# A twelfth table looked up by matmul in the first supertile, in storage that the half-time table takes over

## The diff under test

Table 16 (EXTRA, 1250 rows), gathered before, is looked up by one-hot matmuls in the first supertile and gathered in the others. It uses ten more chunks of the storage for high and low parts that the half-time table used; in the first supertile the half-time table is split into that storage after the extra lookup. Raw, the extra table is staged where the half-time table was, and the half-time table in the first of the staging places. The extra rows of tiles 2 and 3 are kept in the buffer of the second hidden layer until their tile comes up. Two groups of transposes of the first tile stand between the extra lookup and the half lookup. The semaphore counts of the chunks follow.

```diff
 HALF = 18
-COLD = [f for f in range(NF) if f not in HOT and f != HALF] + [HALF]
+
+
+EXTRA = 16
+COLD = [f for f in range(NF) if f not in HOT + [HALF, EXTRA]] + [EXTRA, HALF]
 SLOTS = COLD + HOT
 NH, NC = len(HOT), len(COLD)
-TABLES = HOT + [HALF]
+TABLES = HOT + [EXTRA, HALF]
 NT = len(TABLES)
 
 
 CR = 125
 CHUNKS = [TABLE_ROWS[f] // CR for f in TABLES]
-FROM = [sum(CHUNKS[:h]) for h in range(NT + 1)]
+FROM = [sum(CHUNKS[:h]) for h in range(NH + 1)] + [sum(CHUNKS[:NH])]
...
-PLACE = [h % NB for h in range(NH)] + [3]
+PLACE = [h % NB for h in range(NH)] + [3, 0]
...
+def gathers(n):
+    return AT_EXTRA if n == 0 else NC - 1 if n < NHALF else NC
...
         eT = sb("eT", [P, 2, P // 2, NF + NH, 2])
-        table_hi = sb("table_hi", [CR, FROM[NT], P], f32r)
-        table_lo = sb("table_lo", [CR, FROM[NT], P], f32r)
+        table_hi = sb("table_hi", [CR, NCH + NX, P], f32r)
+        table_lo = sb("table_lo", [CR, NCH + NX, P], f32r)
...
-                for h in range(NI, NH):
+                for h in range(NI, NH + 1 if first else NH):
                     if first:
                         sp.wait_ge(lo_ready, splits(BEFORE[h]))
                         load_table(sp, h)
-                    wait(onehot_ready, NCH * n + FROM[h - NI + 1])
+                    wait(onehot_ready, chunks_of(n) + FROM[h - NI + 1])
                     load_hot_ids(n, h)
                 if first:
-                    sp.wait_ge(lo_ready, splits(BEFORE[NH]))
-                    load_table(sp, NH)
+                    sp.wait_ge(lo_ready, splits(BEFORE[NH + 1]))
+                    load_table(sp, NH + 1)
                     load_weights()
                 if not final:
-                    wait(onehot_ready, NCH * (n + 1))
+                    wait(onehot_ready, chunks_of(n + 1))
...
-                for f in range(NC if gathered(n) else NC - 1):
+                for f in range(gathers(n)):
...
+            def extra_onehots():
+                dve.wait_ge(hot_ids_ready[NH % NI], 16 * (ids_uses(0, NH) + 1))
+                for k in range(NX):
+                    dve.wait_ge(onehot_used, NCH + k - NO + 1)
+                    row = row_number[0:CR, KINDS.index(NX), k:k + 1]
+                    dve.tensor_scalar(onehot[:, k % NO, :], hot_ids[NH % NI][0:CR, :], row, None, ALU.is_equal)\
+                       .then_inc(onehot_ready, 1)
+
 
             def half_onehots(n, c, pairs):
                 dve.wait_ge(half_ids_ready, 16 * (n + 1))
                 for j in pairs:
-                    if c == 0 and j < NO:
-                        dve.wait_ge(onehot_used, NCH * n + NCH - NO + j + 1)
+                    if c == 0 and n == 0 and j == 0:
+                        dve.wait_ge(onehot_used, chunks_of(1))
...
                     split_low(NH)
-                if not gathered(n):
+                    extra_onehots()
+                    half_onehots(n, 0, range(NO // 2))
+                    split_low(NH + 1)
+                    half_onehots(n, 0, range(NO // 2, NX // 2))
+                elif not gathered(n):
                     half_onehots(n, 0, range(NX // 2))
...
             def split_high(h, part=0):
                 a, b = part_of(h, part)
+                if h == NH + 1:
+                    act.wait_ge(onehot_used, chunks_of(1))
                 act.wait_ge(raw_ready[h] if h else first_ready[part], 32)
                 high = act.copy(in_table(table_hi, h, part), staging[h][:, a:b])
...
+            def extra_out():
+                act.copy(eT[:, :, :, AT_EXTRA, :], ps_hot[0][:, 0:2 * P].rearrange("d (i q b) -> d i q b", i=2, b=2))
+                act.copy(h2[:, :, :], ps_hot[0][:, 2 * P:4 * P].rearrange("d (i s) -> d i s", i=2))\
+                   .then_inc(extra_read, 1)
+
+            def extra_to_tile(t):
+                act.wait_ge(dot_done, NB_DOT * (t - 1))
+                act.copy(eT[:, t % 2, :, column0(t) + AT_EXTRA, :],
+                         h2[:, t % 2, :].rearrange("d (q b) -> d q b", b=2)).then_inc(extra_ready, 1)
...
+                if first:
+                    split_high(NH + 1)
+                    extra_out()
                 if not gathered(n):
                     half_out(n, 0)
                 for t in range(ST):
...
+                    if first and t >= 2:
+                        extra_to_tile(t)
                     for g in own:
...
+            def extra_lookup():
+                pe.wait_ge(hot_read[0], hot_uses(0, NH))
+                pe.wait_ge(lo_ready, splits(NH))
+                for k in range(NX):
+                    pe.wait_ge(onehot_ready, NCH + k + 1)
+                    of = onehot[:, k % NO, :]
+                    pe.matmul(ps_hot[0][:, :], table_hi[:, NCH + k, :], of, start=(k == 0), stop=False)
+                    pe.matmul(ps_hot[0][:, :], table_lo[:, NCH + k, :], of, start=False, stop=(k == NX - 1))\
+                      .then_inc(onehot_used, 1)
+
+
             def half_lookup(n, c, first):
                 if c == 0:
                     pe.wait_ge(hot_read[0], hot_uses(n, NH))
                     if first:
-                        pe.wait_ge(lo_ready, splits(NH))
+                        pe.wait_ge(extra_read, 1)
+                        pe.wait_ge(lo_ready, splits(NH + 1))
                 else:
                     pe.wait_ge(dot_read[0], 2 * tile(n, 1) + 1)
...
+                    if first and t < 2:
+                        pe.wait_ge(extra_read, 1)
+                    elif first:
+                        pe.wait_ge(extra_ready, t - 1)
...
                 lookups(n, first)
+                if first:
+                    extra_lookup()
+                    for g in range(2):
+                        transposes(n, 0, g)
                 if not gathered(n):
                     half_lookup(n, 0, first)
...
-                        transposes(n, t, g)
+                        if not (first and t == 0 and g < 2):
+                            transposes(n, t, g)
```

More of the change, by code:

```diff
@@ L73 @@
 PART_ROWS = [TG * BACK, NC - 1 - TG * BACK]
+AT_EXTRA = NC - 2
 NR = 3
@@ L101, in within_reach @@
     for k in range(NS * ST):
-        for f in range(NC if k // ST >= NHALF else NC - 1):
+        for f in range(gathers(k // ST)):
             begun.setdefault((k, f // TG), step)
@@ L110, in within_reach @@
             step += 1 if n else FIRST_CHUNK
+            chunks.append(step)
+        for c in range(0 if n else NX):
+            step += 1
             chunks.append(step)
@@ L219, in dlrm_tower @@
         half_read = sem("half_read")
+        extra_read = sem("extra_read")
+        extra_ready = sem("extra_ready")
         hot_read = [sem(f"hot_read{i}") for i in range(2)]
@@ L273, in landed @@
         def landed(n, part):
-            return 16 * (PART_ROWS[part] * (n + 1) + part * gathered_before(n + 1))
+            return 16 * (PART_ROWS[part] * (n + 1) + part * (gathered_before(n + 1) - 1))
         def groups(n):
@@ L298, in ids_uses @@
         def ids_uses(n, h):
-            return len(range(h % NI, NH, NI)) * n + h // NI
+            return len(range(h % NI, NH, NI)) * n + h // NI + (1 if n and h % NI == NH % NI else 0)
         def chunks(h):
@@ L317, in in_table, with chunks_of @@
             a, b = part_of(h, part)
-            return table[:, FROM[h] + a:FROM[h] + b]
+            at = min(FROM[h], NCH)
+            return table[:, at + a:at + b]
+        def chunks_of(n):
+            return NCH * n + (NX if n else 0)
         def halves(n, c):
@@ L327, in dlrm_tower, with group @@
         LAST = [(NS - 1, t) for t in range(ST)]
-        def group(g):
-            return range(TG * g, min(TG * g + TG, NC))
+        def group(n, g):
+            return range(TG * g, min(TG * g + TG, gathers(n)))
         def load_table(engine, h, part=0):
@@ L368, in load_half_ids @@
             def load_half_ids(n):
-                ids = x["hot_ids"][NH:NH + 1, bass.ds(n * (ST * P), ST * P)].rearrange("a s -> (a s)")
+                ids = x["hot_ids"][NH + 1:NH + 2, bass.ds(n * (ST * P), ST * P)].rearrange("a s -> (a s)")
                 sp.dma_start(half_ids[:, :], ids.partition_broadcast(P)).then_inc(half_ids_ready, 16)
@@ L491, in half_onehots @@
                 for j in pairs:
-                    if c == 0 and j < NO:
-                        dve.wait_ge(onehot_used, NCH * n + NCH - NO + j + 1)
+                    if c == 0 and n == 0 and j == 0:
+                        dve.wait_ge(onehot_used, chunks_of(1))
+                    elif c == 0 and n and j < NO:
+                        dve.wait_ge(onehot_used, chunks_of(n) + NCH - NO + j + 1)
                     elif j >= NO:
                         dve.wait_ge(half_onehot_used, halves(n, c) + 2 * (j - NO + 1))
-                    elif j == 0:
+                    elif c and j == 0:
                         dve.wait_ge(half_onehot_used, halves(n, c))
@@ L499, in half_onehots @@
                         k = 2 * j + b
-                        row = row_number[0:CR, KINDS.index(CHUNKS[NH]), k:k + 1]
```

(11 more changed lines are left out.)

## What the kernel has to compute

```python
e = jnp.stack([tbl_0[ids[:, 0]], ..., tbl_26[ids[:, 26]]], axis=1)      # (2048, 27, 128)
dot = jnp.einsum('bnd,bmd->bnm', e, e)
z = dot.reshape(2048, 27 * 27)[:, idx]                                  # the pairs i < j
h = jnp.concatenate([z, dense_ctx], axis=1)                             # (2048, 351 + 16)
h = jnp.maximum(h @ W_top1 + b_top1, 0.0)
h = jnp.maximum(h @ W_top2 + b_top2, 0.0)
y = h @ W_top3
```

## Baseline

| what | value |
|---|---|
| time, median of 3 runs | 377.65 us (376.38 to 381.5) |
| the profiled execution's own time | 376.66 us |
| its span | 374.9 us |
| PE busy | 342.8 us (91%) |
| POOL busy | 265.3 us (71%) |
| DVE busy | 214.6 us (57%) |
| ACT busy | 107.6 us (29%) |
| POOL gathers, L474 | 264 of 1001 ns, 264.4 us; idle before them 84.0 us, of which issue 69.2 us |
| chain that ended last, by engine | PE 65%, DMA 13%, DVE 6%, issue 5%, POOL 5%, ACT 3% |

### One profiled run, no edit

How to read it: one execution, slowest core, us unless ns; L and a number is a source line. 1 busy time by engine, 2 the same in 40 slices (tenths; PEclk the granted TensorE clock), 3 DMA queues, 4 the chain that set the end, 5 groups by cost and what they waited for, 6 DMA issues and landing times.

```text
span 374.9 us, 9238 instructions
## 1 busy us (share of the span) xinstructions
PE 342.8 (91%) x3768; PEld 298.2 (80%) x3768; DVE 214.6 (57%) x460; ACT 107.6 (29%) x200; POOL 265.3 (71%) x272
## 2 busy tenths in 40 slices
PE   2779789788999999999999999999999999989996
PEld 2556567677977889999987889989987889979885
DVE  2799798441299995252288994212298994212200
ACT  2556451322221212323312112333312122333222
POOL 5777777777778777777777777776777777777200
PEclk9999899999999999999999999999999999999999
DMA  7999924566757412356456712255556522344330
GB/s 200 266 234 234 227 73 109 143 135 140 155 112 176 124 48 52 68 132 134 106 129 142 176 48 52 67 133 133 119 113 151 157 49 56 75 103 103 77 55 21
DMA packets 71138, 45.24 MB, mean 121 GB/s; under 512 B 53100, under 2 KB 59628, under 8 KB 71096
## 3 DMA queue, kind: packets, MB, share of 16 engines
q1 hardware_dynamic: 60578, 25.80, 31.4%
q0 software_dynamic: 8448, 17.32, 18.7%
q10 hardware_dynamic: 2070, 1.53, 1.7%
HBM read 38.75 MB, written 5.87 MB: 119 GB/s over the span
## 4 chain that ended last, share of the span: by engine, by line
PE 65%; DMA 13%; DVE 6%; issue 5%; POOL 5%; ACT 3%; SPq 2%; ACTq 1%; POOLq 0%
PE ps_hot L707 14%; PE ps_hot L709 13%; PE ps_tr_h L764 8%; PE ps_hot L751 7%; PE ps_tr_h L735 6%; PE ps_dot_h L751 6%; DVE onehot L519 5%; POOL rows L474 5%; PE ps_dot_h L786 5%; DMA hot_ids<-in_hot_ids 3%; DMA w<-in_tbl 3%; DMA dots<-in_tbl 3%; PE ps_hot L724 2%; PE ps_dot_h L807 1%; PE ps_hot L725 1%
## 5 line engine op out<-in xcount | busy, mean ns | idle before, releaser
L474 POOL DMA_INDIRECT rows<-in_tbl,cold_ids x264 | 264.4, 1001 | 84.0 <-issue 69.2
L707 PE MATMUL ps_hot<-onehot,table_hi 125*128 125x512 f32 x336 | 134.2, 399 | 19.4 <-DVE onehot L519 15.6
L519 DVE TENSOR_SCALAR onehot<-hot_ids,row_number 125x512 fp32r<-125x512 int32 x336 | 146.6, 489 | 7.8 <-DMA hot_ids<-in_hot_ids 3.8
L709 PE MATMUL ps_hot<-onehot,table_lo 125*128 125x512 f32 x336 | 132.6, 395 | 0.0
L707 PEld LDWEIGHTS ps_hot<-onehot,table_hi 125*128 125x128 f32 x336 | 64.2, 191 | 38.1 <-issue 16.3
L709 PEld LDWEIGHTS ps_hot<-onehot,table_lo 125*128 125x128 f32 x336 | 64.2, 191 | 12.9
L535 DVE COPY eT<-ps_tr_h 128x512 f32<-128x512 f32 (+1 forms) x36 | 23.3, 647 | 61.9 <-PE ps_tr_h L735 58.9
L625 ACT COPY eT<-ps_hot 128x512 f32<-128x512 f32 x40 | 26.5, 662 | 107.0 <-PE ps_hot L709 107.0
L764 PE MATMUL ps_tr_h<-zT,w 128*128 128x128 f32 x360 | 49.2, 275 | 3.7 <-issue 3.7
L764 PEld LDWEIGHTS ps_tr_h<-zT,w 128*128 128x128 f32 x360 | 44.3, 191 | 4.6 <-issue 4.5
L735 PE MATMUL ps_tr_h<-ident,rows 128*128 128x128 f32 x264 | 40.8, 276 | 0.9 <-ACT eT L617 0.7
(11 more groups left out here) (45 smaller groups left out, 145.7 us busy)
## 6 DMA issues: line engine op xcount, KB each, us to landing
hot_ids<-in_hot_ids SPq DMA_DIRECT2D x40, 256.0 KB
dots_scratch<-dots SPq DMA_DIRECT2D x62, 87.8 KB
rows<-in_tbl,cold_ids POOLq DMA_INDIRECT x264, 2.8
zT<-dots_scratch SPq DMA_DIRECT2D x47, 58.5 KB
w<-in_tbl SPq DMA_DIRECT2D x3, 448.0 KB
dots<-in_tbl SPq DMA_DIRECT2D x2, 560.0 KB
dots<-in_tbl SPq DMA_DIRECT2D x2, 448.0 KB
w<-in_tbl SPq DMA_DIRECT2D x1, 560.0 KB
```

The costliest lines, as they stand in the source:

```text
L474: pool.indirect_dma_start(out=rows[k % NR][:, f, :], out_offset=None, in_=x["cold"][f][:, :], in_offset=bass.IndirectOffsetOnAxis(ap=cold_ ...
L519: dve.tensor_scalar(onehot[:, c % NO, :], hot_ids[h % NI][0:CR, :], row, None, ALU.is_equal).then_inc(onehot_ready, 1)
L707: pe.matmul(ps_hot[h % 2][:, :], table_hi[:, c, :], onehot[:, c % NO, :], start=(c == FROM[h]), stop=False)
L709: pe.matmul(ps_hot[h % 2][:, :], table_lo[:, c, :], onehot[:, c % NO, :], start=False, stop=(c == FROM[h + 1] - 1)).then_inc(onehot_used, 1)
```

## A guess before measuring

The prediction took TensorE to set the pace, with the gathers' chain ending together with it. Lookup 4.9 plus split 3.9, less 0.5, 0.5 and 0.8, gave 7.0 us lost: 384.6 us, range 378.5 to 389.0 us.

## On the chip

Run time went up by 3.0%.

The changed kernel takes 389.6 us (median of ten runs, 386.62 to 395.03) against 377.36 us before. The ratio is 1.030, with a 95% interval of 1.0252 to 1.0348: slower by about 3%. The profiled execution took 389.99 us, its span is 387.9 us (before 374.9).

The account below looks back on a forecast made before the run.

Parts of the forecast that it names:

- TensorE sets the end, and four gathers less only give slack: Whole kernel: TensorE sets the pace, so about 5.0 us of gathers taken off GpSimd ends up as slack.
- gathers on the path: End of the chain from 320 us: gathers bound it, 5.0 us come off, 372.7 us; faster by over 2% given 0.04.
- The lookup costs 4.6 to 4.9 us: First supertile: ten added chunks of lookup, paced by VectorE's one-hots, cost TensorE's chain 4.6 to 4.9 us.
- The two credits of 0.5 us: First supertile: four transposes fewer on TensorE, and two transposed groups moved ahead into the split, each save about 0.5 us.
- The split in series costs 3.9 us: After the extra lookup: ScalarE's copies and VectorE's subtraction for the half-time table run in series, adding 3.9 us.
- The half lookup gets 0.8 us shorter: Half-time table's lookup: four of its ten one-hots are made early, saving about 0.8 us.
- Nothing downstream absorbs the delay: Behind the added work: no later wait of TensorE would absorb the 7.0 us loss.

## Review

### Why the prediction had the direction and missed the size

The forecast was 384.6 us, from a loss of 7.0 us. The change costs 12.2 us by the medians (377.36 to 389.6), at the upper end of the range of 378.5 to 389.0 us: the ratio of 1.030 puts the 377.65 us that the forecast started from at 389.0 us, and the median lies 0.6 us above that. A change within 2% had been given the larger chance, 0.55, and slower by over 2% only 0.41. That the outcome lies so near the range's edge owes nothing to the mechanism: about half of the loss, the clock's, was not in the sum.

**The main cause.** Two things make most of the loss, of about the same weight. The first is the extra lookup, right on TensorE's chain: with it alone, and no second split of the half-time table, the kernel took 383.97 us, 1.48% over the kernel before (about 5.6 us; by the interval 2.9 to 8.3). The second is TensorE's clock. The split, held until the lookup has left the storage, leaves TensorE idle for 3.3 us, after which the profile shows a granted clock of 0.50, half of full speed, until about 82 us and again a low one from 106 to 110 us. With useless matmuls in TensorE's idle stretches, and all the work of the change, the kernel took 382.99 us at a mean clock of 0.995 to 0.996; that is 6.6 us under the changed kernel's median, or 7.3 us by the ratios (1.030 less 1.0106, of 377.4 us). The profiles show much the same. From the first matmul behind the first supertile's ten lookups to the second supertile's first lookup, one execution each, it takes 42.9 us before, 48.4 us with the extra lookup alone, 50.5 us with all the work and TensorE's idle stretches filled, and 56.9 us in the changed kernel: 5.5 us for the lookup, 2.1 us for the split behind it, and 6.4 us for the clock.

Point by point:

- *TensorE sets the end, and four gathers less only give slack:* held. With the four gathers left out and nothing in their place the kernel took 378.47 us, a ratio of 1.0025 (0.9985 to 1.0065), where gathers on the path would have brought it to 372.4 us.
- *The lookup costs 4.6 to 4.9 us:* its ten chunks took 4.8 us in the trace. The two credits of 0.5 us, for four transposes less and for transposes moved ahead into the split, are not seen: with the lookup alone the kernel lost 5.6 us, though its interval is too wide to exclude them. In that kernel TensorE waits 2.69 us at the fourth tile's first layer, where it waited 1.49 us before. The layer reads products that come back through memory, and we take the wait for that; this is argued from the program, as the profile names no releaser.
- *The split in series costs 3.9 us:* it took 3.9 us in the chain (1.26, 1.14 and 1.50 us), and 0.25 us more until the first matmul. How much of that reaches the end is less clear: with the clock kept up, the whole change cost 1.06% (1.8 to 6.2 us by the interval), no more than the lookup alone.
- *The half lookup gets 0.8 us shorter:* this step failed. It got 1.5 us longer (4.6 us, before 3.1), since it ran at half clock (with idle TensorE time filled, its matmuls and the first tile's products ran at a clock of 1.00). The sum had no term for the clock at all: the first tile's products took 5.6 us instead of 3.5, and the wait of 2.46 us with the slow stretch behind it added another 2.5 us by the second dense layer of the fourth tile.
- *Nothing downstream absorbs the delay:* held. From the second supertile's first lookup to the end it is 271.0 us before and 270.5 us after. Within the first supertile 1.25 us were made up, between the first tile's products and the fourth tile's transposes.

The forecast counted the hole as idle time only. The trace of the kernel before already holds such a stretch: after 2.15 us of waiting TensorE's matmuls follow each other at 0.43 us, and from 47.60 us on at 0.23 us; the granted clock is 0.54 and 0.61 on average from 44 to 46 and from 46 to 48 us.

```profile
44.11 0.72 PE L707 MATMUL ps_hot<-onehot,table_hi 125*128 125x512 f32 x1 [2.15 <-ACT eT L625]
44.63 0.63 PE L709 MATMUL ps_hot<-onehot,table_lo 125*128 125x512 f32 x1
...
47.60 0.39 PE L707 MATMUL ps_hot<-onehot,table_hi 125*128 125x512 f32 x1
```

The Trainium skill has the missing term, in TensorE: Matmul & The Clock Gate, section HAM oscillation — how this bites in real kernels: a wait in which TensorE idles throttles it again, so that the next stretch starts at the low clock. The trace agrees, with 0.50 right behind the idle 3.3 us; there it is a wait for DMA, here one for ScalarE and VectorE. It does not happen behind every wait: with the extra lookup alone, 2.69 us of idling left the clock at 1.00.

Not settled: a kernel with the same hole, made by holding back the half-time table's split, but with no extra lookup, had a low clock in and behind it for some 7 us in its profile, and there the stretch up to the second supertile's first lookup was 5.6 us longer, but over all runs it lost only about 1 us (ratio 1.0025, 0.9982 to 1.0068). So the hole by itself is not shown to cost its 4 us, and in the times, the shares of the hole's length and of the lookup in what is left with the clock kept up (1.06%) are not told apart.

### What to carry to other kernels

When a change makes TensorE wait for other engines, price the wait twice: its length, and the matmuls behind it at half clock, read from rows at either level (here 3.5 us of products became 5.6 us). A table that takes over another one's storage puts its own preparation on the path, even if that preparation ran unseen before. Taking work off an engine that ends together with another gains nothing when the work is put on the other one.

### What the runs showed of the hardware

TensorE's low clock lasted far longer than the idle time that came before it: after 3.3 us of idling, with transposes just ahead, the granted clock was 0.50 for some 13 us, although TensorE had work in most of them; it came back only some 4.7 us into the first tile's products. In the kernel with the hole alone, the clock was low for some 7 us: the last 2 us of an idle stretch of 4.04 us and 4.8 us of work behind it, the half lookup and transposes close together. The Trainium skill, TensorE: Matmul & The Clock Gate, section Part 1: The HAM clock gate (the "warmup" mystery), says that "the default state is throttled, and activity releases the throttle"; the windows agree, as 26 matmuls of no use kept the granted clock at 1.00 in the same stretch and made the kernel 6.6 us faster than without them.

Idle stretches of much the same length are followed by a low clock in one execution and not in another. In the kernel before, 2.20 us of idling ahead of 20.59 us left the clock at 1.00, and 2.15 us ahead of 44.11 us was followed by a low clock until 47.6 us; in the changed kernel 2.40 us ahead of 20.27 us was followed by one, and with the lookup alone 2.69 us ahead of 96.67 us was not. These are single executions, and what decides it is not shown.

The mean clock differs from run to run of one kernel: the changed kernel's timed runs have mean clocks from 0.965 (395.03 us) to 0.991 (386.86 us).
